# Sums over the embedding dimension moved from VectorE to adding transfers, and one more tile of the first layer split

**Profiler page.** The page is one execution under the profiler, slowest core; times in us unless marked ns, Lnnn a source line. Parts: engine busy times, 40 slices in busy tenths (PEclk is TensorE's granted clock), DMA queues, the critical chain, the costliest instruction groups (busy, mean ns, idle before and its releaser), DMA issues.

```text
span 1600.2 us, 15402 instructions
## 1 busy us (share of the span) xinstructions
PE 1471.0 (92%) x4560; PEld 839.7 (52%) x4560; DVE 1428.4 (89%) x1097; ACT 485.8 (30%) x513; POOL 1013.5 (63%) x642
## 2 busy tenths in 40 slices
PE   0168999999999999999999999999999999999999
PEld 0024555565555555565555655555555655556555
DVE  0247999989999899999999899998999999998996
ACT  0012333333332333233332323333332332333232
POOL 7778888888888778685868868686786830000000
PEclk9989999999999999999999999999999999999999
DMA  3676778967777767776787676767777666775520
GB/s 96 128 160 158 187 174 200 232 138 175 168 170 167 187 169 163 170 166 152 175 188 190 145 169 164 174 162 180 173 166 178 150 162 159 184 191 143 118 59 0
DMA packets 112621, 255.68 MB, mean 160 GB/s; under 512 B 23667, under 2 KB 54108, under 8 KB 112566
## 3 DMA queue, kind: packets, MB, share of 16 engines
q1 hardware_dynamic: 92132, 249.68, 63.6%
q0 software_dynamic: 20416, 5.43, 3.8%
q10 hardware_dynamic: 18, 0.01, 0.0%
HBM read 236.40 MB, written 18.62 MB: 159 GB/s over the span
## 4 chain that ended last, share of the span: by engine, by line
PE 67%; DVE 18%; issue 8%; POOL 2%; DMA 2%; SPq 1%; ACT 0%; DVEq 0%; POOLq 0%; ACTq 0%
PE acc L762 39%; DVE prod L548 9%; PE acc L772 9%; PE acc L768 8%; PE acc L769 8%; DVE low L568 6%; POOL emb L370 2%; PE ps_m L796 2%; DMA shift_x<-x_dram 1%; DVE cur L614 1%; PE ps_m L788 1%; PE ps_m L786 1%; SPq L247 1%; DVE cur L619 1%; PE ps_m L803 0%
## 5 line engine op out<-in xcount | busy, mean ns | idle before, releaser
L370 POOL DMA_INDIRECT emb<-in_tbl,ids_now x624 | 1005.0, 1611 | 282.4 <-issue 187.2
L762 PE MATMUL acc<-prod,w_sb 128*128 128x512 f32 (+1 forms) x2056 | 941.7, 596 | 33.9 <-DVE prod L558 18.9
L548 DVE TENSOR_TENSOR prod<-tile_x,tile_h 128x1280 f32<-128x1280 f32 x512 | 739.0, 1490 | 59.9 <-PE acc L772 32.8
L485 ACT ACTIVATE high<-prod 128x1024 fp32r<-128x1024 f32 (+1 forms) x318 | 363.7, 1144 | 934.7 <-PE acc L772 673.6
L762 PEld LDWEIGHTS acc<-prod,w_sb 128*128 128x128 f32 (+1 forms) x2056 | 389.1, 190 | 406.4 <-issue 365.7
L568 DVE TENSOR_TENSOR low<-prod,high 128x1024 fp32r<-128x1024 f32 (+1 forms) x318 | 423.4, 1332 | 1.5 <-ACT high L485 1.5
L768 PE MATMUL acc<-high,w_high 128*128 128x512 f32 (+1 forms) x700 | 403.7, 577 | 0.0
L542 DVE TENSOR_TENSOR prod<-shift_x 117x1536 f32<-117x1536 f32 x127 | 256.8, 2023 | 30.6 <-PE acc L772 27.4
L769 PE MATMUL acc<-high,w_low 128*128 128x512 f32 (+1 forms) x700 | 275.7, 394 | 0.0
L772 PE MATMUL acc<-low,w_high 128*128 128x512 f32 (+1 forms) x700 | 221.7, 405 | 39.0 <-DVE low L568 38.3
L768 PEld LDWEIGHTS acc<-high,w_high 128*128 128x128 f32 (+1 forms) x700 | 132.1, 189 | 93.0 <-issue 71.5
(11 more groups left out here) (50 smaller groups left out, 208.0 us busy)
## 6 DMA issues: line engine op xcount, KB each, us to landing
tile_x<-x_dram SPq DMA_DIRECT2D x160, 512.0 KB, 9.3
shift_x<-x_dram SPq DMA_DIRECT2D x480, 156.0 KB
tile_h<-h_dram SPq DMA_DIRECT2D x128, 512.0 KB, 7.6
emb<-in_tbl,ids_now POOLq DMA_INDIRECT x624, 2.4
h_dram<-next_h SPq DMA_DIRECT2D x32, 256.0 KB, 4.9
x_dram<-emb_t SPq DMA_DIRECT2D x30, 256.0 KB, 2.5
x_dram<-emb_t SPq DMA_DIRECT2D x32, 56.0 KB, 2.1
w_sb<-in_w SPq DMA_DIRECT2D x1, 704.0 KB, 7.8
```

Of the source, the lines that this page charges most:

```text
L370: nc.gpsimd.indirect_dma_start(out=emb[:, p, f * DIM:(f + 1) * DIM], out_offset=None, in_=tables[f], in_offset=bass.IndirectOffsetOnAxis(a ...
L485: nc.scalar.activation(high[0:rows, part, 0:slab.split, :], prod[0:rows, slot, tiles, :], ACT.Copy).then_inc(high_made, 1)
L548: last = nc.vector.tensor_tensor(prod[:, slot, :, piece:piece + PIECE], tiles[:, :, cols], h[:, u:u + 1, cols].broadcast_to([PART, XT, PIE ...
L762: last = nc.tensor.matmul(acc, w, prod[0:rows, slot, c, :], start=slab.first and c == 0, stop=slab.last and not slab.split and c == many - 1)
```

**Starting point.**

| what | value |
|---|---|
| time, median of 3 runs (lowest, highest) | 1603.06 us (1600.78, 1603.41) |
| the profiled execution: time, span | 1602.04 us, 1600.2 us |
| TensorE busy | 1471.0 us, 92% |
| VectorE busy | 1428.4 us, 89% |
| ScalarE busy | 485.8 us, 30% |
| GpSimd busy | 1013.5 us, 63%; 624 gathers of 1611 ns on average |
| DMA, mean and the hardware queue's share | 160 GB/s, 63.6% |
| TensorE's waits for VectorE's low parts (L772) | 38.3 us in 36 waits |
| VectorE's add of the odd phase, 128x1024 (L614) | 1.22 us each, 15 times |
| VectorE's adds of `direct` (L586, L591, L599, L607) | 0.69, 0.43, 0.29 and 0.28 us |
| VectorE's adds of `cur1` (L619, L624, L631) | 0.69, 0.42 and 0.29 us |
| low part of two tiles, of three tiles (L568) | 1.23 us, 1.76 us |

**Computes.**

```python
z0 = jnp.einsum('bid,bjd->bdij', x0, x0).reshape(B, D, F0 * F0)        # F0 = 39, D = 16
cur0 = jax.nn.relu(jnp.einsum('bdk,kl->bld', z0, W0))                   # 128 channels
next_h, direct0 = jnp.split(cur0, 2, axis=1)                            # 64 and 64
z1 = jnp.einsum('bid,bjd->bdij', x0, next_h).reshape(B, D, F0 * Fk)
cur1 = jax.nn.relu(jnp.einsum('bdk,kl->bld', z1, W1))                   # 128 channels
z = jnp.sum(jnp.concatenate([direct0, cur1], axis=1), axis=-1)          # 192 features
h = jnp.concatenate([z, dense_ctx], axis=1)
h = jnp.maximum(h @ W_top1 + b_top1, 0.0)
h = jnp.maximum(h @ W_top2 + b_top2, 0.0)
y = h @ W_top3
```

**Patch.** The adds of the sums over the 16 dimensions leave VectorE. `relu0` and `relu1` still write `direct` and `cur1`, a new `relu1_odd` on ScalarE writes the odd phase to a tile `cur1_odd` of its own, and GpSimd issues five transfers for each of the two sums: four that add into their target, each halving the columns, and a copy to the features. A stage is issued behind the gather of a given field, after a wait for the stage before. The sum of `direct` of a block is made during that block, that of `cur1` during the next. The small network of a pair of blocks runs one block later. In the first layer's group of four tiles three are split, where two were.

```diff
-SPLIT0, SPLIT1 = [2, 0], [2, 2, 3, 2]
+SPLIT0, SPLIT1 = [3, 0], [2, 2, 3, 2]
...
+STAGES = 5
+CUR1_AT, DIRECT_AT = [20, 25, 29, 32, 35], [22, 27, 31, 34, 38]
...
+        SUM_SEM = 16 * STAGES
...
+            def add_direct(b, stage):
+                if stage == 0:
+                    pool.wait_ge(cur0_ready, 2 * b + 2)
+                    pool.dma_start(direct[0:HALF, :], direct[HALF:, :], accum_op=ALU.add).then_inc(direct_sums, 16)
+                    return
+                pool.wait_ge(direct_sums, SUM_SEM * b + 16 * stage)
+                if stage < STAGES - 1:
+                    n = COLS >> stage
+                    pool.dma_start(direct[0:HALF, 0:n], direct[0:HALF, n:2 * n],
+                                   accum_op=ALU.add).then_inc(direct_sums, 16)
+                elif b % 2:
+                    if b > 1:
+                        pool.wait_ge(m1_done, b // 2)
+                    pool.dma_start(feat_b[0:HALF, PART:], direct[0:HALF, 0:PART]).then_inc(direct_sums, 16)
+                else:
+                    if b > 0:
+                        pool.wait_ge(dsum_moved, b // 2)
+                    pool.dma_start(dsum, direct[0:HALF, 0:PART]).then_inc(direct_sums, 16)
+
+            def add_cur1(b, stage):
+                if stage == 0:
+                    pool.wait_ge(cur1_both, b + 1)
+                    pool.dma_start(cur1_odd[:, :], cur1[:, :], accum_op=ALU.add).then_inc(cur1_sums, 16)
+                    return
+                pool.wait_ge(cur1_sums, SUM_SEM * b + 16 * stage)
+                if stage < STAGES - 1:
+                    n = COLS >> stage
+                    pool.dma_start(cur1_odd[:, 0:n], cur1_odd[:, n:2 * n], accum_op=ALU.add).then_inc(cur1_sums, 16)
+                else:
+                    if b > 1:
+                        pool.wait_ge(m1_done, b // 2)
+                    at = b % 2 * PART
+                    pool.dma_start(feat_a[:, at:at + PART], cur1_odd[:, 0:PART]).then_inc(cur1_sums, 16)
+
+            def sums(b, f):
+                if b >= 1 and f in CUR1_AT:
+                    add_cur1(b - 1, CUR1_AT.index(f))
+                if f in DIRECT_AT:
+                    add_direct(b, DIRECT_AT.index(f))
+
+            def gather_and_sum(p, b, rows_in):
+                for f in rest:
+                    gather(p, [f], lambda f: rows_in)
+                    sums(b, f)
...
-                gather(1, rest, lambda f: gathered[1])
+                gather_and_sum(1, 2 * g - 2, gathered[1])
...
-                    gather(0, rest, lambda f: gathered[0])
+                    gather_and_sum(0, 2 * g - 1, gathered[0])
+            for b in range(BLOCKS - 3, BLOCKS):
+                for f in rest:
+                    sums(b, f)
...
             def relu0(b, p, end, first=False):
                 act.wait_ge(used, end)
                 if not first:
-                    act.wait_ge(direct_summed, b)
+                    act.wait_ge(direct_sums, SUM_SEM * b)
                     act.wait_ge(h_stored[p], 16 * b)
...
+            def relu1_odd(b, end):
+                act.wait_ge(used, end)
+                if not fixed(b, 0):
+                    act.wait_ge(cur1_sums, SUM_SEM * b)
+                nc.scalar.activation(cur1_odd[:, :], acc1[:, :], ACT.Relu).then_inc(cur1_both, 1)
...
+                    if i == 0 and not first:
+                        relu1_odd(b - 1, slab_at(b, -N0))
...
-                    if not first:
-                        if i == 0:
-                            add_odd(b - 1, slab_at(b, -N0))
-                        if i == 1:
-                            halve_cur1(b - 1)
-                        if i == 2:
-                            quarter_cur1(b - 1)
-                        if i == 3:
-                            sum_cur1(b - 1, PART - at, pair if odd else pair - 1, not odd)
-                    if i == steps.halve_direct:
-                        halve_direct(b)
-                    if i == steps.halve_direct + 1:
-                        quarter_direct(b)
-                    if i == steps.halve_direct + 2:
-                        sum_direct(b)
-                    if i == steps.join_direct:
-                        join_direct(b, at, pair, odd)
```

More of the change, by code:

```diff
@@ L67 @@
 SLOTS, HIGHS, LAG = 4, 2, 2
-Steps = namedtuple("Steps", "relu0_odd evacuate_1 halve_direct move_dsum join_direct relu1 relu0_even transpose evacuate "
+Steps = namedtuple("Steps", "relu0_odd evacuate_1 relu1 relu0_even transpose evacuate "
                    "own_shift_1 l1_even_end next_0 next_0_end next_1")
-STEPS = Steps(relu0_odd=1, evacuate_1=None, halve_direct=5, move_dsum=8, join_direct=10, relu1=9, relu0_even=13,
+STEPS = Steps(relu0_odd=1, evacuate_1=None, relu1=9, relu0_even=13,
               transpose=16, evacuate=18, own_shift_1=None, l1_even_end=8, next_0=8, next_0_end=12, next_1=20)
-FIRST_STEPS = Steps(relu0_odd=9, evacuate_1=10, halve_direct=13, move_dsum=17, join_direct=20, relu1=12, relu0_even=21,
+FIRST_STEPS = Steps(relu0_odd=9, evacuate_1=10, relu1=12, relu0_even=21,
                     transpose=25, evacuate=27, own_shift_1=4, l1_even_end=12, next_0=16, next_0_end=20, next_1=24)
+STAGES = 5
+CUR1_AT, DIRECT_AT = [20, 25, 29, 32, 35], [22, 27, 31, 34, 38]
 def splits(slabs):
@@ L130, in cin_kernel @@
         cur1 = sb("cur1", [PART, COLS])
-        dsum = sb("dsum", [PART, PART])
+        cur1_odd = sb("cur1_odd", [PART, COLS])
         w0_sb = sb("w0_sb", [K0, len(PAIRS0), CH])
@@ L148, in cin_kernel @@
         small = sb("small", [PART, PAIR])
-        dsum_odd = small[0:HALF, 0:PART]
+        dsum = small[0:HALF, 0:PART]
         y_now = small[HALF:HALF + 1, :]
@@ L196, in cin_kernel @@
         cur1_both = sem("cur1_both")
[L197 to L204, removed]
+        direct_sums = sem("direct_sums")
+        cur1_sums = sem("cur1_sums")
+        dsum_moved = sem("dsum_moved")
+        last_feat_a = sem("last_feat_a")
         context_in = sem("context_in")
@@ L338, in body @@
                     load_h(1)
+                if more_h:
+                    sp.wait_ge(made, x_free_0)
+                    load_x(x_next, 0)
                 if context is not None:
@@ L344, in body @@
                 if more_h:
-                    sp.wait_ge(made, x_free_0)
-                    load_x(x_next, 0)
                     sp.wait_ge(made, shift_free_1)
@@ L356, in body @@
                     load_x(x_next, 1)
-            body(0, context=(0, 0))
-            body(1)
+            body(0)
+            body(1, context=(0, 0))
             with sp.Fori(1, PAIRS - 1) as g:
[L361 to L364, removed]
+                at = sp.snap(g * PAIR)
+                body(2 * g)
+                body(2 * g + 1, context=(g, at))
+            body(BLOCKS - 2, more_x=False)
+            body(BLOCKS - 1, more_x=False, more_h=False, context=(PAIRS - 1, BATCH - PAIR))
         @block.gpsimd
@@ L423, in relu0 @@
                                      ACT.Relu).then_inc(cur0_ready, 1)
-            def move_dsum(b):
-                act.wait_ge(direct_summed, b + 1)
-                nc.scalar.activation(dsum_odd, dsum[HALF:, :], ACT.Copy).then_inc(dsum_odd_ready, 1)
             def relu1(b):
@@ L431, in relu1 @@
                 if not fixed(b, 0):
-                    act.wait_ge(feat_a_ready, b)
+                    act.wait_ge(cur1_sums, SUM_SEM * (b - 1) + 16)
                 nc.scalar.activation(cur1[:, :], acc1[:, :], ACT.Relu).then_inc(cur1_even, 1)
+            def relu1_odd(b, end):
[3 more added lines that the diff above has]
+                nc.scalar.activation(cur1_odd[:, :], acc1[:, :], ACT.Relu).then_inc(cur1_both, 1)
             def evacuate_first():
@@ L448, in evacuate, with move_dsum @@
                                      ACT.Copy).then_inc(emb_t_ready, 1)
+            def move_dsum(pair):
+                act.wait_ge(direct_sums, SUM_SEM * (2 * pair + 1))
+                if not fixed(pair, 0):
+                    act.wait_ge(m1_done, pair)
+                nc.scalar.activation(feat_b[0:HALF, 0:PART], dsum, ACT.Copy).then_inc(dsum_moved, 1)
             def hidden1(turn, cols):
@@ L490, in _, with body @@
             act.wait_ge(weights_in, 16 * 8)
-            def body(b, more_x=True, more_h=True, turn=None, cols=slice(0, PAIR), at=None):
+            def body(b, more_x=True, more_h=True, turn=None, at=None, pair=None):
                 slabs, steps = slabs_of(b), steps_of(b)
@@ L497, in body @@
                         round_high(slabs, i, slab_at(b, 0), split_at(b))
+                    if i == 0 and not first:
+                        relu1_odd(b - 1, slab_at(b, -N0))
                     if i == steps.relu0_odd:
                         relu0(b, 1, slab_at(b, 8 if first else 0), first)
-                    if i == 6 and turn is not None:
-                        hidden1(turn, cols)
                     if i == steps.evacuate_1:
                         evacuate(1)
-                    if i == steps.move_dsum:
```

(82 more changed lines are left out.)

**Forecast.** TensorE bounds most of a block before; after, the ring through GpSimd's gathers decides. 13 x 14 = 182 us lost, less some 10 us won in the last blocks, gives 1775 us; predicted 1770 us, between 1650 and 1860.

**After the run.** Change in run time: +12.6%.

The changed kernel takes 1805.18 us (1799.98 to 1808.33, 4 runs) against 1603.24 us before (4 runs): 1.1262 times as long, 95% interval 1.1227 to 1.1297. One of the four runs before was slow, at 2609.74 us, and is left out of the ratio; the other three lie between 1600.78 and 1603.41 us. The profiled execution has a span of 1806.5 us against 1600.2 us.

What follows compares the result with a forecast made beforehand.

Steps and rivals of the forecast that it cites:

- The main cause, a wait of ScalarE: The next block's even-phase `relu0` waits for the last `direct` transfer, issued behind gather 38; ScalarE stands still about 22 us.
- The ring of a block: GpSimd and landing 92 us plus about 13 us to the next release: 105 us against 90.3, over thirteen blocks 182 us lost.
- the gather behind the release: Gather 0, released by the transpose, took 12 us; gathers might go faster, so the last sum lands ahead of `relu0`.
- The price of the other side: If the last sum lands ahead of `relu0`, freed VectorE time and cheaper tiles count: near 1555 us; faster had chance 0.14.
- 10 us of cheaper tiles: On TensorE a whole tile costs 0.86 us, a split one 0.69 us; about 62 more split tiles save 10 us.
- 38 us of waits for VectorE: TensorE's waits for low parts, 38.3 us in all, where VectorE's adds stand at block starts; most would go.

**Why the prediction was right, and where its sizes were off.**

**The main cause, a wait of ScalarE: right.** The prediction was that the next block's `relu0` would wait for the last of the transfers that sum `direct`, because that transfer is issued on GpSimd behind the last of 39 gathers, and that ScalarE, which works in program order, would hold the rounding of slab 14 back with it. The trace shows that wait in all thirteen blocks whose sum is issued between gathers, 296.9 us in all, and 208.7 us of TensorE waiting for the rounded parts. With a second tile for `direct`, so that `relu0` need not wait, and the same gathers, transfers and split tiles, the kernel took 1609.65 us (one run) in place of 1805.18 us: this wait is 195.5 of the 202 us lost. That GpSimd's additional work or the additional 24 MB of traffic were the brake is ruled out by the same run, which has both.

**The ring of a block: right, with the base too low.** The prediction counted 105 us a block, as the way from the release of the gathers through 39 gathers, ten transfers, `relu0`, three slabs and the next transpose. Blocks 2 to 12 took 105.8 us on average. It set that against 90.3 us, one odd block of the kernel before; the mean there is 93.3 us, since every second block also carries the small network. So 12.5 us a block were lost and not 14. That the 105 us came out so well is in part luck: in the eleven rings from 351 us on it was 90.4 us on average from the release to `relu0`, where 92 were counted, and 15.4 us from `relu0` to the next release, where 13 were counted.

One thing in this ring deserves more weight than the prediction gave it. It named the gather behind the release, 12 us long, only as something that might go faster. In the changed kernel that gather took 8.0 to 14.9 us, 12.2 us on average, behind eleven of the twelve releases, and that is about as much as each block lost. Behind the first release it took 1.27 us, and that ring was 97.6 us long; the ten after it were 102.8 to 108.6 us. So the wait of `relu0` makes the whole kernel follow GpSimd's ring, and the long gather is, by an estimate from these rows (105.8 - 12.2 + 1.3 = 94.9 us without it, against 93.3 us before), most of what makes that ring too long. No run took this gather away by itself.

**Not in the sum: the start and the clock.** Blocks 0 and 1 lost 66.6 us, where two times 14 us were counted. In block 0 the sum's first add is issued only at 209.6 us, `relu0` was due at 187.9 us and waited 47.86 us. That is the main reason why 1805 us came and not the forecast 1770. The ring also held a cost that the prediction did not name: after a stall of 16.38 us TensorE's granted clock is 0.53, close to its lower level of 1.2 GHz, and the same work takes 6.54 us in place of 3.98 us; over all thirteen stalls it is some 1.9 us more on average. With fp32r matmuls of 512 columns the distance of two is 0.43 us in that stretch and 0.23 us elsewhere. The Trainium skill, "TensorE: Matmul & The Clock Gate", section "Wait — 56ns, not 53.3ns?", has 426.7 and 215.7 ns for 512 columns at the two levels; this trace agrees for the lower and is some 15 ns above it for the upper.

**The price of the other side: wrong.** As the way to a faster kernel the prediction had 1555 us, from 10 us of cheaper tiles and most of 38 us of waits for VectorE. With the known waits taken away (two tiles for `direct`, the sum of `cur1` issued six to ten gathers earlier, one move later) the kernel took 1597.88 us. The step that failed is the adding up of the two terms. In the steady state a pair of blocks became 4.7 us shorter, some 33 us over seven pairs, and it did so with two split tiles as well as with three (181.37 and 181.44 us, 186.09 us before): the 10 us of the tile do not come on top. The tile is no saving by itself either: the third split tile put alone into the kernel before took 1611.0 us, 0.5% more, because its subtraction falls on VectorE, for which TensorE then waits (51.4 us of waits for low parts, against 38.3 us). Nor were the 38.3 us all to be had in the steady state: 14.2 us of them lie in the first 265 us. What was won was mostly spent in block 1, which took 23.5 us longer than before because another wait of ScalarE for a transfer (31.48 us) remained, and behind the last `relu0`, where 5.9 us more passed.

**What stays open.** Whether a place for the ten transfers exists at which no engine waits at all was not tried. With the transfers of `direct` issued eleven or twelve gathers earlier the kernel took 1626.2 to 1653.95 us: the waits at `relu0` fell to 74.3 us, those at `relu1` for the other sum rose from 45.0 to 85.4 us.

**What to carry to other kernels.**

Work that is moved to an idle engine's queue takes the place in time of what stands ahead of it there: before moving it, find the last instruction ahead of it in that queue, its time relative to the consumer, and what the consumer's engine does next in its program. If the moved work frees a buffer, try a second buffer first: here it was worth 195.5 us, and the earlier issue places 151 to 179 us. And what the relief of another engine can win is read from a steady stretch, not from the sum of the waits over the whole trace, part of which lies at the start; nor do that relief and a saving on the bounding engine simply add up.

**What had not been expected of the hardware.**

The ten transfers of a block are all on the software queue, which grew from 5.43 to 29.56 MB. The Trainium skill, "DMA: Bandwidth & Descriptors", section "SWDGE vs HWDGE vs iDMA", says that accumulating in a transfer is tied to GpSimd's queue; no run here tried another engine.

In the changed kernel an adding transfer takes GpSimd longer to issue (0.82 to 1.19 us) than a plain one (0.56 to 0.64 us). The 512 KB add issued at 821.26 us released ScalarE at 832 us, so from issue to landing it took nearly 11 us beside the loads.

Single gathers take far longer than the 1 to 3 us of the others. In the changed kernel they are the first ones after a release by the transpose (8.0 to 14.9 us in eleven blocks; in one it took 1.27 us), and before it eight such gathers took 12.03 or 14.60 us. In the run with two tiles the first gathers took 15.0 us three times, behind waits of 6.2 to 7.7 us, and 1.6 us twice, behind waits of 2.1 and 2.3 us. But long gathers stand elsewhere too, with no wait ahead of them: 23.93 us once in the kernel before, 28.59 us with the transfers of `direct` earlier, 28.80 us with two split tiles, and 45.23 us five times in the kernel before with the third split tile alone.

The traces show one thing that these gathers share. Of the 38 gathers above 5 us in the seven traces, 37 end 0.8 to 0.9 us after the first pause that VectorE makes once they have begun. The gather of 14.68 us in the changed kernel ends at 786.42 us, and VectorE, busy without a gap since before it began, pauses at 785.56 us for 0.61 us. Most gathers end within 3 us while VectorE works without a pause as well, so what makes one of them long stays open; no run put a pause there. In the changed kernel these gathers lie inside the ring of each block.
